# Attention interleaved with v's statistics, v's padding made early, first statistics 8 blocks later

**Trace summary.** How to read it: one execution, slowest core, us unless ns; L and a number is a source line. 1 busy time by engine, 2 the same in 40 slices (tenths; PEclk the granted TensorE clock), 3 DMA queues, 4 the chain that set the end, 5 groups by cost and what they waited for, 6 DMA issues and landing times.

```text
span 1261.0 us, 16138 instructions; the slowest of 8 cores (1255.1 to 1261.0 us)
## 1 busy us (share of the span) xinstructions
PE 1208.2 (96%) x6382; PEld 1015.4 (81%) x6382; DVE 973.7 (77%) x1126; ACT 599.7 (48%) x1072; POOL 134.1 (11%) x244
## 2 busy tenths in 40 slices
PE   4899879999999999999999999999899999999998
PEld 3778667777777777777777777777899999999998
DVE  2567664989989998989989888978732577786787
ACT  4333424666566666575756565542200244343355
POOL 2011002100010101010101001001000111111110
PEclk9999989999999999999999999999955799999999
DMA  9999963474756665656657574539078578778624
GB/s 261 226 227 248 262 157 101 117 200 119 203 123 194 144 178 141 178 135 184 153 149 182 155 179 95 146 73 257 20 210 211 175 237 263 253 247 259 203 109 162
DMA packets 44490, 224.98 MB, mean 178 GB/s; under 512 B 7004, under 2 KB 7877, under 8 KB 28758
## 3 DMA queue, kind: packets, MB, share of 16 engines
q0 software_dynamic: 20704, 119.95, 37.7%
q1 hardware_dynamic: 23468, 100.95, 27.0%
q10 hardware_dynamic: 244, 3.06, 0.8%
HBM read 146.51 MB, written 77.41 MB: 178 GB/s over the span
## 4 chain that ended last, share of the span: by engine, by line
PE 80%; DVE 3%; ACT 2%; DMA 1%; issue 1%; ACTq 0%; DVEq 0%
PE banks L749 41%; PE banks L994 14%; PE banks L935 11%; PE banks L765 8%; DVE v_sum_a L1055 1%; PE banks L819 1%; DMA v_sum_b<-in_x 1%; PE banks L867 1%; ACT x_turned L1362 1%; PE banks L838 1%; PE banks L798 1%; PE banks L858 0%; ACT v_last_tap L1425 0%; ACT x_moving L1362 0%; PE banks L979 0%
## 5 line engine op out<-in xcount | busy, mean ns | idle before, releaser
L749 PE MATMUL banks<-x_moving,x_turned 128*128 128x480 f32 x3072 | 760.8, 403 | 22.7 <-DMA constants<-in_const 16.3
L749 PEld LDWEIGHTS banks<-x_moving,x_turned 128*128 128x128 f32 x3072 | 582.1, 190 | 180.4 <-issue 65.3
L1055 DVE SCALAR_TENSOR_TENSOR v_sum_a<-v_rows_a,v_dw,v_sum_a 96x1024 f32<-96x1024 f32 (+2 forms) x168 | 272.9, 1647 | 37.2 <-ACT v_sum_a L1421 34.3
L1055 DVE SCALAR_TENSOR_TENSOR v_sum_b<-v_rows_b,v_dw,v_sum_b 96x1024 f32<-96x1024 f32 (+1 forms) x161 | 271.5, 1710 | 24.8 <-ACT v_sum_b L1421 22.0
L1549 ACT ACTIVATE y<-banks,bias_all 128x128 f32<-128x128 f32 x384 | 109.6, 368 | 171.7 <-PE banks L994 171.7
L935 PE MATMUL banks<-out_w,v_in 97*128 97x96 f32 x1016 | 147.5, 315 | 0.0
L1291 DVE TENSOR_TENSOR bands<-constants,spread 128x264 f32<-128x264 f32 x384 | 143.1, 425 | 3.3 <-PE banks L994 2.1
L935 PEld LDWEIGHTS banks<-out_w,v_in 97*128 97x128 f32 x1016 | 144.9, 231 | 0.0
L765 PE MATMUL banks<-v_x,w_fold 96*96 96x512 f32 x256 | 131.3, 593 | 2.0 <-ACT v_rows_b L1399 1.3
L1399 ACT ACTIVATE v_rows_b<-banks,v_bias 96x512 f32<-96x512 f32 x64 | 46.8, 732 | 134.6 <-PE banks L765 134.6
L1399 ACT ACTIVATE v_rows_a<-banks,v_bias 96x512 f32<-96x512 f32 x64 | 47.1, 736 | 132.9 <-PE banks L765 132.9
(11 more groups left out here) (226 smaller groups left out, 667.4 us busy)
## 6 DMA issues: line engine op xcount, KB each, us to landing
x_turned_raw<-in_x_tiles SPq DMA_DIRECT2D x64, 576.0 KB, 6.5
v_x<-in_x POOLq DMA_DIRECT2D x48, 768.0 KB, 11.0
v_in<-v SPq DMA_DIRECT2D x32, 768.0 KB, 6.3
x_in<-in_x_blocks SPq DMA_DIRECT2D x32, 768.0 KB, 8.3
v<-v_last_tap POOLq DMA_DIRECT2D x31, 768.0 KB, 9.4
out<-y POOLq DMA_DIRECT2D x72, 256.0 KB, 5.2
v<-v_sum_a POOLq DMA_DIRECT2D x16, 768.0 KB, 7.3
v<-v_sum_b POOLq DMA_DIRECT2D x16, 768.0 KB, 7.2
```

The source lines that it names most:

```text
L749: ins = nc.tensor.matmul(bank(k)[:, 0:LAGN], xt[:, slot, start:start + 128], xm[:, first:first + 5, p * C:(p + 1) * C], start=(r == 0 and ...
L1055: return nc.vector.scalar_tensor_tensor(made, rows, v_dw[:, t:t + 1], made, ALU.mult, ALU.add)
```

**Old kernel.**

- median of 3 runs: 1267.66 us (1264.81 to 1270.19)
- profiled execution, its own time: 1263.23 us
- profiled execution, span of the slowest core: 1261.0 us (the eight: 1255.1 to 1261.0)
- TensorE busy: 1208.2 us, 96% of the span
- VectorE busy: 973.7 us, 77%
- ScalarE busy: 599.7 us, 48%
- GpSimd busy: 134.1 us, 11%
- mean granted TensorE clock of the cores: 0.958 to 0.962 of full speed
- chain that ended last: TensorE 80%, of it L749 41%, L994 14%, L935 11%, L765 8%

**Computes.**

```python
def _L0_conv_ref(x, qkv_w, qkv_dw_w, proj_w):
    qkv = _conv(_conv(x, qkv_w, 'VALID'), qkv_dw_w, 'SAME', groups=3 * C)
    q, k, v = jnp.split(qkv, 3, axis=1)            # rs: (B, heads, hd, H * W)
    q, k, v = (rs(q), rs(k), rs(v))
    q = q / jnp.maximum(jnp.linalg.norm(q, axis=-1, keepdims=True), EPS)
    k = k / jnp.maximum(jnp.linalg.norm(k, axis=-1, keepdims=True), EPS)
    attn = jnp.einsum('bhcn,bhdn->bhcd', q, k) * scale
    attn = jax.nn.softmax(attn, axis=-1)
    out = jnp.einsum('bhcd,bhdn->bhcn', attn, v).reshape(B, C, H, W)
    return _conv(out, proj_w, 'VALID')

def _dynamic_weight(x, w1, gamma, beta, running_mean, running_var, w2, b2):
    h1 = jnp.mean(x, axis=(2, 3)) @ w1.T
    h1 = (h1 - running_mean) * jax.lax.rsqrt(running_var + BN_EPS) * gamma + beta
    return (jax.nn.sigmoid(h1) @ w2.T + b2).reshape(x.shape[0], DIM, K, K)

x = x + _L0_conv_ref(_gn(x), ...)      # _gn: group norm, 32 groups
x = x + _L1_conv_ref(_gn(x), ...)      # depthwise 3x3 with _dynamic_weight, plus bias
```

**Patch.** The first statistics, and what hangs on them, move from block 86 to 94, and the first pair of v from 97 to 105. Between the lag products and the mixing, the two transposes of attention stand among v's products and no longer behind them; banks are reassigned so that they can. Three matmuls whose results are not read (`stay_busy`) are added among the last small ones. GpSimd fills the padding of v after the seventh ring piece and no longer after `v_x`; only the zeros of xe still wait for `v_x`. `EARLY`, `V_FIRST` and the order are all that changes: the mixing is as it was.

```diff
-EARLY = 86
-V_FIRST = 97
+EARLY = 94
+V_FIRST = 105
 V_STEP = (BLOCKS - 2 - V_FIRST) / (NU * UP)
@@ PE_STEPS
-            + [f"lag_v{k}" for k in range(3)] + ["lags_turned"] + [f"dots_v{k}" for k in range(3)] + ["v_x"]
-            + ["dots_t", "logits", "attn_proj", "x1_total", ...
+            + [f"lag_v{k}" for k in range(3)] + ["dots_t", "lags_turned", "dots_v0", "dots_v1", "logits", "dots_v2", "v_x"]
+            + ["attn_proj", "x1_total", ...
@@ GpSimd
-            pool.wait_ge(pe_did, at(PE_STEPS, "v_x"))
+            pool.wait_ge(pe_did, at(PE_STEPS, f"ring{RING_EARLY - 1}"))
             pool.wait_ge(pads, V_RING)
             nc.gpsimd.memset(v_pad[:, :, :], 0.0).then_inc(pads, 1)
...
             nc.gpsimd.memset(v_pad[0:C, :, 0], 0.0).then_inc(pad_zeros, 1)
+            pool.wait_ge(pe_did, at(PE_STEPS, "v_x"))
+            for r in (0, H + 1):
+                nc.gpsimd.memset(xe[:, r, :], 0.0).then_inc(xe_zeros, 1)
@@ TensorE
+            dve("dots_ring")
+            step(nc.tensor.transpose(bank(6)[0:C, 0:C], dots[:, C:QK], ident_c))
+
+            def lag_dots_v(k):
+                act(f"lag_v{k}")
+                for d in range(k * VD, min((k + 1) * VD, NL)):
+                    ins = nc.tensor.matmul(dots_v_bank(k)[:, d % VD * C:(d % VD + 1) * C], lagw_v[:, d, :], w_v,
+                                           start=True, stop=True)
+                step(ins)
+
+            def stay_busy(n):
+
+                a, _ = CONSTS["ident"]
+                nc.tensor.matmul(bank(2)[:, 0:n], ct[:, a:a + 128], ct[:, 0:n], start=True, stop=True)
+
             act("lag_v0")
             for j, (d, _) in enumerate(TAP_LAGS_TURNED):
                 ins = nc.tensor.transpose(...)
             step(ins)
-            dve(f"lag_dots{NL - 1}")
-            for k in range(3):
-                act(f"lag_v{k}")
-                ...
+            lag_dots_v(0)
+            lag_dots_v(1)
+            dve("dots_k")
+            step(nc.tensor.transpose(bank(6)[0:C, C:2 * C], att[:, 1, :], ident_c))
+            lag_dots_v(2)
             act("lags_turned")
             ...                                            # the nine products of v_x
-            dve("dots_ring")
-            step(nc.tensor.transpose(bank(3)[0:C, 0:C], dots[:, C:QK], ident_c))
-            dve("dots_k")
-            step(nc.tensor.transpose(bank(3)[0:C, C:2 * C], att[:, 1, :], ident_c))
             dve("attn")
-            step(nc.tensor.matmul(bank(3)[0:C, 2 * C:3 * C], att[:, 4, :], w_projT[:, :], start=True, stop=True))
+            step(nc.tensor.matmul(bank(6)[0:C, 2 * C:3 * C], att[:, 4, :], w_projT[:, :], start=True, stop=True))
+            stay_busy(2 * C)
             dve("out_w")
-            step(nc.tensor.matmul(bank(3)[0:C, 4 * C:4 * C + 1], out_w, v_total[:, :], start=True, stop=True))
+            step(nc.tensor.matmul(bank(6)[0:C, 4 * C:4 * C + 1], out_w, v_total[:, :], start=True, stop=True))
+            stay_busy(2 * C)
             dve("sums1")
-            step(nc.tensor.matmul(bank(3)[0:K1, 3 * C:4 * C], fold[:, :], const_("avg_sum", C), start=True, stop=True))
+            step(nc.tensor.matmul(bank(6)[0:K1, 3 * C:4 * C], fold[:, :], const_("avg_sum", C), start=True, stop=True))
+            stay_busy(2 * C)
```

More of the change, by code:

```diff
@@ L290 @@
             + [f"ring{j}" for j in range(RING_EARLY, len(EDGES))] + ["ring_qk"]
-            + [f"lag_v{k}" for k in range(3)] + ["lags_turned"] + [f"dots_v{k}" for k in range(3)] + ["v_x"]
-            + ["dots_t", "logits", "attn_proj", "x1_total", "mean_row", "v_quad", "x1_squares", "means1", "hidden", "dynamic",
+            + [f"lag_v{k}" for k in range(3)] + ["dots_t", "lags_turned", "dots_v0", "dots_v1", "logits", "dots_v2", "v_x"]
+            + ["attn_proj", "x1_total", "mean_row", "v_quad", "x1_squares", "means1", "hidden", "dynamic",
                "taps_turned", "bias_row", "spread"])
@@ L493, in build @@
         select_loaded = sem("select_loaded")
-        pads, pad_zeros = sem("pads"), sem("pad_zeros")
+        pads, pad_zeros, xe_zeros = sem("pads"), sem("pad_zeros"), sem("xe_zeros")
         mixed, mixed_taken = sem("mixed"), sem("mixed_taken")
@@ L517, in pairs_of, with dots_v_bank @@
             return rows[:, first:first + UB, dx:dx + W, :].rearrange("c j w a -> c j (w a)")
+        def dots_v_bank(k):
+            return bank(4 + k)[0:C, :] if k < 2 else bank(7)[0:C, 128:]
         def ring_bank(j):
@@ L677, in _ @@
                 nc.gpsimd.memset(rows[C:K1, :, :], 1.0).then_inc(pads, 1)
-            pool.wait_ge(pe_did, at(PE_STEPS, "v_x"))
+            pool.wait_ge(pe_did, at(PE_STEPS, f"ring{RING_EARLY - 1}"))
             pool.wait_ge(pads, V_RING)
             nc.gpsimd.memset(v_pad[:, :, :], 0.0).then_inc(pads, 1)
-            pool.wait_ge(pads, V_RING + 1)
             nc.gpsimd.memset(fold[:, 0:C], 0.0).then_inc(pads, 1)
-            for r in (0, H + 1):
-                nc.gpsimd.memset(xe[:, r, :], 0.0).then_inc(pads, 1)
-            pool.wait_ge(pads, V_RING + 4)
+            pool.wait_ge(pads, V_RING + 2)
             nc.gpsimd.memset(v_pad[C:K1, :, 1], 1.0).then_inc(pads, 1)
@@ L688, in _ @@
             pool.wait_ge(pad_loaded, 16)
-            pool.wait_ge(pads, V_RING + 5)
+            pool.wait_ge(pads, V_RING + 3)
             nc.gpsimd.memset(v_pad[0:C, :, 0], 0.0).then_inc(pad_zeros, 1)
+            pool.wait_ge(pe_did, at(PE_STEPS, "v_x"))
+            for r in (0, H + 1):
+                nc.gpsimd.memset(xe[:, r, :], 0.0).then_inc(xe_zeros, 1)
             pool.wait_ge(mixed, halves_done("unit", 0))
@@ L900, in _ @@
             step(ins)
-            dve("dots_ring")
-            step(nc.tensor.transpose(bank(3)[0:C, 0:C], dots[:, C:QK], ident_c))
-            dve("dots_k")
-            step(nc.tensor.transpose(bank(3)[0:C, C:2 * C], att[:, 1, :], ident_c))
             dve("attn")
-            step(nc.tensor.matmul(bank(3)[0:C, 2 * C:3 * C], att[:, 4, :], w_projT[:, :], start=True, stop=True))
+            step(nc.tensor.matmul(bank(6)[0:C, 2 * C:3 * C], att[:, 4, :], w_projT[:, :], start=True, stop=True))
+            stay_busy(2 * C)
             dve("out_w")
-            step(nc.tensor.matmul(bank(3)[0:C, 4 * C:4 * C + 1], out_w, v_total[:, :], start=True, stop=True))
+            step(nc.tensor.matmul(bank(6)[0:C, 4 * C:4 * C + 1], out_w, v_total[:, :], start=True, stop=True))
+            stay_busy(2 * C)
             dve("sums1")
-            step(nc.tensor.matmul(bank(3)[0:K1, 3 * C:4 * C], fold[:, :], const_("avg_sum", C), start=True, stop=True))
+            step(nc.tensor.matmul(bank(6)[0:K1, 3 * C:4 * C], fold[:, :], const_("avg_sum", C), start=True, stop=True))
+            stay_busy(2 * C)
             dve("out_w1")
-            pe.wait_ge(pads, V_RING + 5)
+            pe.wait_ge(pads, V_RING + 3)
             def half_free(h):
@@ L1191, in _ @@
             pe("dots_t")
-            step(nc.vector.tensor_tensor(att[:, 0, :], bank(3)[0:C, 0:C], dots[:, QK:QK + C], ALU.add))
+            step(nc.vector.tensor_tensor(att[:, 0, :], bank(6)[0:C, 0:C], dots[:, QK:QK + C], ALU.add))
             after("dots_kq")
@@ L1196, in _ @@
             pe("logits")
-            step(nc.vector.scalar_tensor_tensor(att[:, 2, :], bank(3)[0:C, C:2 * C], nrm[:, 8:9], const_("off_head", C),
+            step(nc.vector.scalar_tensor_tensor(att[:, 2, :], bank(6)[0:C, C:2 * C], nrm[:, 8:9], const_("off_head", C),
                                                 ALU.mult, ALU.add))
@@ L1206, in _ @@
             step(nc.vector.tensor_scalar(att[:, 4, :], att[:, 3, :], nrm[:, 2:3], None, ALU.mult))
+            pe("v_x")
             step(nc.vector.tensor_copy(v_total[:, :], bank(7)[0:C, C:K1]))
             pe("attn_proj")
-            step(nc.vector.tensor_copy(out_w, bank(3)[0:C, 2 * C:3 * C]))
+            step(nc.vector.tensor_copy(out_w, bank(6)[0:C, 2 * C:3 * C]))
             pe("x1_total")
-            dve.wait_ge(pads, V_RING + 5)
-            step(nc.vector.tensor_scalar(fold[:, C:K1], bank(3)[0:C, 4 * C:4 * C + 1], st0[:, 0:1], -1.0, ALU.add, ALU.mult))
-            step(nc.vector.tensor_tensor(st1[:, 0:1], bank(3)[0:C, 4 * C:4 * C + 1], st0[:, 0:1], ALU.add))
+            dve.wait_ge(pads, V_RING + 3)
+            step(nc.vector.tensor_scalar(fold[:, C:K1], bank(6)[0:C, 4 * C:4 * C + 1], st0[:, 0:1], -1.0, ALU.add, ALU.mult))
+            step(nc.vector.tensor_tensor(st1[:, 0:1], bank(6)[0:C, 4 * C:4 * C + 1], st0[:, 0:1], ALU.add))
             pe("mean_row")
-            step(nc.vector.tensor_copy(out_w1[C:K1, :], bank(3)[C:K1, 3 * C:4 * C]))
+            step(nc.vector.tensor_copy(out_w1[C:K1, :], bank(6)[C:K1, 3 * C:4 * C]))
             for k in range(3):
@@ L1220, in _ @@
                 step(nc.vector.tensor_tensor(v_lags[:, k * VD:k * VD + n, :],
-                                             bank(4 + k)[0:C, 0:n * C].rearrange("p (d a) -> p d a", a=C),
```

(3 more changed lines are left out.)

**Estimate beforehand.** TensorE was taken to set the pace in all three places changed. 1267.7 - 9 - 1.5 gave about 1257 us, or 1243 to 1249 with the clock kept (40%); it took 1255, range 1240 to 1263.

**Outcome.** New time over old: 0.9857, so faster.

| | before | after |
|---|---|---|
| median | 1267.89 us (1264.81 to 1270.19, 4 runs) | 1249.59 us (1247.44 to 1251.62, 4 runs) |
| ratio to before, 95% interval | | 0.9857 [0.9828, 0.9886] |
| profiled execution, span of the slowest core | 1261.0 us | 1245.2 us |
| mean granted clock of the cores | 0.958 to 0.962 | 0.968 to 0.975 |

The kernel is 18.3 us faster by the medians and 15.8 us by the spans of the two profiled executions. Some executions of every kernel, before and after alike, run slower on one die, and the medians given from here on leave them out. The page of the kernel after: the span, TensorE's busy time, and the granted clock in 40 slices.

The account below looks back on a forecast made before the run.

Parts of the forecast that it names:

- About 9 us from the moments: Stage one, block 87: with the statistics eight blocks later, TensorE's 8.61 us stall nearly goes; some 9 us come off.
- The strongest counter-case: Stage one: VectorE, with later taps packed closer, holds v's pairs back and gives the 9 us back, ending at about 1266.
- 1.5 us from the interleaving: Small stage before the mixing: attention's transposes stand among v's products, v_x becomes the last thing awaited at about 908; 1.5 us gained.
- Unread matmuls free of cost: Last small matrices before the mixing: the three unread matmuls lie in TensorE's waits and cost nothing.
- The clock: 40% for it being kept, worth 8 us: Mixing, at 0.50 before: if the filling keeps the clock up, three preloaded units save about 8 us; 40% chance.

**Why the prediction was nearly right, and where it was off.**

The main cause is that TensorE no longer stands still in stage one for the moments, the statistics of x. Before, it waited 7.4 to 9.9 us for them at block 87 on every core (mean 8.5), and the 18 matmuls behind the wait ran partly at the fallen clock (5.75 us, 4.20 after). Eight blocks later the wait is 0.6 us. Moved alone, the statistics bring the kernel from 1266.7 to 1258.0 us; put back alone, they bring it from 1249.6 to 1259.9 us. That is 8.7 and 10.3 us of the 18.3. The rest lies behind stage one: with the new order and the early padding added, without the unread matmuls, the kernel took 1253.9 us, and with them 1249.6 us. The means of the eight cores' spans, which scatter less than the slowest core (median over the executions), go the same way: 1258.8 us, 1250.8 us with the statistics moved, 1246.5 us with the new order too, 1242.9 us with the unread matmuls.

- **About 9 us from the moments.** The forecast was a stall of 8.6 us gone but for up to a microsecond, 1.4 us of slow matmuls gone, and nothing behind with slack to swallow it. It came so in the main: 8.7 us less up to the end of stage one in the traces, 8.7 to 10.3 us in the medians.
- **The strongest counter-case, VectorE too full for pairs of v that stand 2% closer.** It came in small. VectorE's busy share from 300 to 400 us rose from 91.2% to 93.5% (the forecast had about 93%), and TensorE's waits on the pairs' bank went from 2.0 to 3.4 us in all. With the statistics put back and only the pairs left late and close, stage one behind the moments took 1.1 us longer than with both put back, and the medians, 1259.6 and 1259.9 us, do not resolve it.
- **1.5 us from the interleaving.** The mechanism came as forecast, but the gain was twice as large: sums to mixing went from 10.12 to 7.14 us, 3.0 us less. Two terms were mis-sized. v's last product was put at 5.2 us after the sums were ready and ended 4.5 us after, together with attention. And from there to the mixing took 2.05 us where the forecast left 2.8: the last matrices shrank (projection to mixing 2.2 us, 2.6 before), as the clock no longer fell among them. The forecast also passed over what the early padding does. The first mixing matmul waits for it. Before, the padding took 4.3 us from the end of v's last product (906.79 to 911.09 us), and after, the mixing begins 2.05 us behind that product. An estimate from these rows: with the padding still behind v's last product, some 2.2 of the 3.0 us would not have come. No run separates the two.
- **Unread matmuls free of cost.** Sums to mixing is 7.14 us with and without them, as forecast.
- **The clock: 40% for it being kept, worth 8 us.** This step failed, in its ground and in its shape. The ground for 40% was that half of the last 3 us before the mixing would stay idle; TensorE was busy in all 3.00 us, and the clock was carried into the mixing on all eight cores. It was lost again there at two further waits that the forecast did not ask for. One comes after unit 0, for VectorE's dot products of v and the bank behind them (about 1 us in two pieces; cores 0, 1 and 6 fell there). The other comes after unit 3, 5.9 to 7.9 us for the next load, on the five that were left. So the stretch up to the channels shrank by 2.1 to 5.1 us and not 8. On the five cores the first four units were done 11.9 us sooner, and the wait for the load took back 5.9 to 7.9 us: they gained 3.8 to 5.1 us. Core 1, with 6.9 us of full clock and no such wait, gained 3.6 us; the slowest core, 6, got 2.4. Taking the unread matmuls out cost 4.3 us by the medians of four runs each (1253.9 against 1249.6), 3.6 us by the cores' mean spans, and 2.6 us of this stretch in the traces.

The forecast of 1255 us lay 5.4 us too high. Its sum without a kept clock was 1257 us, and it took 2 us off for the 40% chance of one. The interleaving gave 1.5 us more than it had, and the kept clock 3.6 us on the mean core where it had counted 2. The other 2 us or so are not resolved: the traces account for 15.3 us of the 18.3, and single runs of the kernel spread by some 4 us.

What made the clock behave so was tested by cutting the loads of units 3 to 8 to almost nothing. Two cores then ran all nine units at 1.00 (42.7 us from mixing to channel), while four that had lost it at the first wait stayed at 0.50 and took 71 to 72 us, with TensorE fully busy and DMA nearly idle. Hence, in this kernel, the same mixing matmuls ran at either clock: they kept 1.00 for as long as the units lasted, and at 0.50 they did not bring 1.00 back. What stays open: which cores fall at the 1 us wait (the edit meant to remove that wait joined its two halves to 1.39 us instead, and all eight fell in the traced execution), why two cores fell at 28.5 us among one-column matmuls, and what brings the clock back in the channels, whose matmuls differ from the mixing's in rows (128 against 97) as well as in columns (128 against 96). Mixing with 128 columns was not tried.

The Trainium skill (TensorE: Matmul & The Clock Gate, HAM oscillation) says that waits for DMA between bursts throttle the clock so that the next burst starts cold. The trace agrees: 7.81 us of waiting for v_in, then 14.02 us for two units, which had taken 7.36 us ahead of the wait. The Trainium skill (TensorE: Matmul & The Clock Gate, Part 1) says that "the default state is throttled, and activity releases the throttle"; here measurement decides otherwise, as the mixing was busy in full from 906 to 960 us on the slowest core and stayed at 0.50.

**What to carry to other kernels.**

A one-off wait of the pacing engine in a long stream is worth about its length plus the slow stretch behind it (here 8.0 and 1.5 us gone, of which 8.7 us arrived). Look for the step that waits for another engine's chain, and move the step. Here TensorE took up the moments about 11 us after VectorE had begun on the last piece of x; 3.6 us of it were aggregation and, on the slowest core, 2.9 us a wait of VectorE for ScalarE; shortening that chain instead was not tried. When the sum is to count a kept clock, go on to the next wait behind the one being filled, and to the DMA share of the stretch that gets faster: here the wait for a load took back 5.9 to 7.9 of 11.9 us. The time is that of the slowest of eight cores, and what a kept clock brought differed from core to core (2.1 to 5.1 us, and 2.4 on the slowest), so price such a gain nearer to its minimum than to its mean.

**What the runs showed of the hardware.**

- The granted clock has memory. With the loads cut, two cores at 1.00 kept it in the mixing (96 columns, 128 columns of weights, float32) for 38 us; at 0.50 the same matmuls left it there for over 50 us with TensorE 100% busy. It returned only once the channels had begun (128 x 128 weights, 128 columns). Windows of core 6, after, in which the channels begin at 971.0 us:

```profile
950.00:960.00 10.00, 10.00 (x49) 9.98 (x49) 2.35 (x5) 0.00 (x0) 0.00 (x0) 0.50 0.58 156
960.00:980.00 20.00, 17.86 (x99) 17.48 (x99) 10.62 (x23) 3.12 (x12) 1.11 (x2) 0.59 0.53 167
980.00:1000.00 20.00, 20.00 (x181) 20.00 (x181) 13.08 (x29) 7.60 (x29) 3.77 (x7) 1.00 0.66 193
```

- A wait of 1.39 us in one piece, after 3.8 us at full clock in the mixing, cost the clock on eight cores of eight in the traced execution; 0.42 and 0.57 us around 0.41 us of work cost it on 17 of 32 cores in four kernels.
- Three unread matmuls of 192 columns, 0.52 to 0.57 us each, placed in waits of 0.35 to 0.37 us, delayed nothing: 7.14 us for the stretch either way.
